# First attention's weight products inside its down projection, and router logits taken from the gate product

**Profile.** How to read it: one execution, slowest core, us unless ns; L and a number is a source line. 1 busy time by engine, 2 the same in 40 slices (tenths; PEclk the granted TensorE clock), 3 DMA queues, 4 the chain that set the end, 5 groups by cost and what they waited for, 6 DMA issues and landing times. The chain is left out here.

```text
span 2395.6 us, 38738 instructions
## 1 busy us (share of the span) xinstructions
PE 2167.9 (90%) x13254; PEld 1919.6 (80%) x13254; DVE 1724.0 (72%) x3559; ACT 1272.2 (53%) x2870; POOL 722.4 (30%) x709
## 2 busy tenths in 40 slices
PE   7999978999999997999979768989998998996896
PEld 6888767989898886888858657878887887886686
DVE  6544546878888886544478668888887887886785
ACT  4333245767677774433245336666665666664442
POOL 3100003323223222100034444444443443442344
PEclk9999978989999998999989979999999999999898
DMA  5000120000000002000020021111111221122001
GB/s 181 1 0 0 43 90 12 0 12 0 11 0 0 1 0 99 1 1 0 3 86 1 11 79 45 44 37 45 45 45 37 52 46 36 45 54 66 5 1 36
DMA packets 40391, 76.04 MB, mean 32 GB/s; under 512 B 12482, under 2 KB 19972, under 8 KB 37124
## 3 DMA queue, kind: packets, MB, share of 16 engines
q1 hardware_dynamic: 40260, 74.33, 11.0%
HBM read 34.99 MB, written 2.10 MB: 15 GB/s over the span
## 5 line engine op out<-in xcount | busy, mean ns | idle before, releaser
L1935 POOL TENSOR_TENSOR mha_swapped<-mha_swapped,mha_sin 128x512 f32<-128x512 f32 x128 | 166.1, 1303 | 319.3 <-DMA mha_swapped<-mha_raw 318.8
L512 ACT ACTIVATE moe_silu<-bank 128x512 f32<-128x512 f32 x112 | 67.1, 599 | 322.4 <-PE bank L63 322.4
L593 DVE TENSOR_TENSOR moe_h<-moe_silu,bank 128x512 f32<-128x512 f32 x112 | 77.0, 688 | 199.6 <-ACT moe_silu L512 199.0
L1939 POOL TENSOR_TENSOR mha_raw<-mha_raw,mha_swapped 128x512 f32<-128x512 f32 x128 | 174.9, 1368 | 138.5 <-DVE mha_raw L1966 138.5
L1035 ACT ACTIVATE mha_core_p<-bank,mha_core_neg_max 128x512 f32<-128x512 f32 (+3 forms) x256 | 133.4, 525 | 115.8 <-DVE mha_core_neg_max L1026 115.8
L61 PE MATMUL bank<-moe_xT_hi,moe_w_hi 128*128 128x512 f32 x448 | 181.0, 404 | 0.0
L62 PE MATMUL bank<-moe_xT_lo,moe_w_hi 128*128 128x512 f32 x448 | 179.6, 401 | 0.0
L63 PE MATMUL bank<-moe_xT_hi,moe_lo 128*128 128x512 f32 x448 | 178.5, 398 | 0.0
L1500 POOL TENSOR_TENSOR mla_q_sin<-mla_q,mla_sin 128x128 f32<-128x128 f32 x128 | 56.3, 460 | 353.0 <-ACT mla_q L1428 352.9
L1046 DVE TENSOR_SCALAR mha_core_p<-mha_core_p,mha_core_inv 128x512 f32<-128x512 f32 (+3 forms) x256 | 156.6, 633 | 6.8
L1073 DVE TENSOR_TENSOR mla_core_pT_lo<-bank,mla_core_pT_hi 128x384 fp32r<-128x384 f32 (+1 forms) x192 | 114.9, 599 | 64.2 <-ACT mla_core_pT_hi L1067 63.5
(11 more groups left out here) (310 smaller groups left out, 7700.9 us busy)
## 6 DMA issues: line engine op xcount, KB each, us to landing
mha_swapped<-mha_raw SPq DMA_DIRECT2D x256, 128.0 KB, 2.2
mha_nat_nat<-in_L_attn_pairs SPq DMA_DIRECT2D x8, 1024.0 KB, 9.5
moe_nat<-in_L_ffn_tiles SPq DMA_DIRECT2D x4, 1536.0 KB, 12.3
moe_nat<-in_L_ffn_tiles SPq DMA_DIRECT2D x4, 1152.0 KB, 9.3
mla_batch<-mla_down SPq DMA_DIRECT2D x4, 640.0 KB, 3.2
x<-in_L_attn_hidden_states SPq DMA_DIRECT2D x4, 512.0 KB, 7.3
mla_nat_o<-in_L_attn_w_o SPq DMA_DIRECT2D x1, 2048.0 KB, 10.9
ffn_nat_g<-in_L_ffn_w_gate SPq DMA_DIRECT2D x2, 1024.0 KB, 7.8
```

What stands on the lines that cost most here:

```text
L593: dve.tensor_tensor(h[n % 2][:], silu[n % 2][:], u_bank[n % 2][:], ALU.mult).then_inc(s_h, 1)
L1935: pool.tensor_tensor(swapped[:, i, :], swapped[:, i, :], sin[:], ALU.mult).then_inc(s_sin, 1)
L1939: pool.tensor_tensor(raw[:, i, :], raw[:, i, :], swapped[:, i, :], ALU.add).then_inc(s_rot, 1)
```

**Timings so far.**

- median of 3 runs: 2399.71 us
- profiled execution, its own time: 2397.57 us
- its span in the trace: 2395.6 us
- TensorE busy: 2167.9 us (90%)
- VectorE busy: 1724.0 us (72%)
- ScalarE busy: 1272.2 us (53%)
- GpSimd busy: 722.4 us (30%)
- first mixture block: about 0 to 289 us
- attention's weight stage: about 289.9 to 331 us
- attention's down projection, up to the first heads: about 331 to 385 us
- TensorE busy, 60 to 120 us (mixture): 59.70 of 60.00 us
- TensorE busy, 360 to 370 us: 5.93 of 10.00 us

**Reference program.**

```python
def moe(x):                                   # x: tokens x 256
    scores = sigmoid(x @ gate_w.T)            # 8 experts
    topk_w, topk_idx = top_k(scores, 2)
    topk_w = topk_w / (topk_w.sum(-1) + 1e-20) * 2.5
    shared = silu(x @ shared_wg.T) * (x @ shared_wu.T) @ shared_wd.T   # width 352
    h = silu(einsum('td,efd->etf', x, exp_wg)) * einsum('td,efd->etf', x, exp_wu)  # 8 x 176
    routed = weighted sum over the two chosen experts of h @ exp_wd
    return shared + routed

def mla(x):                                   # 16 heads
    cq = rms_norm(x @ w_qa.T, q_a_ln_w)       # 192
    q = cq @ w_qb.T                           # per head 128 plain, 64 rotated
    ckv = x @ w_kva.T                         # 64 latent, 64 rotated key
    kv = rms_norm(ckv[..., :64], kv_a_ln_w) @ w_kvb.T     # per head 128 keys, 128 values
    out = softmax(causal((q_plain . k_plain + rope(q_pe) . rope(k_pe)) * scale)) @ v
    return out @ w_o.T

x = x + 0.5 * moe(ln(x)); x = x + mla(ln(x)); x = x + 0.5 * moe(ln(x))
x = x + 0.5 * ffn(ln(x)); x = x + mha(ln(x)); x = x + 0.5 * ffn(ln(x))
```

**Patch.** Mixture blocks: the separate logits product is gone. The shared tile that holds the router's columns now comes first (the host orders the rows so), ScalarE copies its gate product out of PSUM, TensorE turns the copy with four transposes after tile 1's product, and scores, ranking and the gates' transposes come later in the batch: ranking after VectorE's product 1, the gates at tile 3 instead of 2.

First attention: the host lays the weights out so that no weight is transposed on the chip. The down projection's weights are split whole. q's rotated rows are copied and split (ScalarE, GpSimd). The 16 groups of weight products are divided over the four batches of the down projection, with 2 PSUM banks instead of 6; layer norm statistics are made one batch at a time; and the weight stage as a block of its own is gone. ScalarE takes a batch's projection out of PSUM first and squares it later, from SBUF. The output weights load in this block, after the small tables.

```diff
...
 
                 def route(b):
 
-                    pe.wait_ge(x.lo, b * KD + KD)
+                    pe.wait_ge(s_gate_tile, b + 1)
                     for t in range(TB):
-                        for k in range(KD):
-                            last = mm3(pe, misc[:, t * NE:(t + 1) * NE], x.k(k, slice(t * P, (t + 1) * P)),
-                                       tile(ST - 1, up_at("g", k, router)), t == 0 and k == 0, k == KD - 1)
+                        last = pe.transpose(misc[:, t * P:(t + 1) * P], gate_tile[:, t * P:(t + 1) * P], c.ident[:])
                     last.then_inc(s_logits, 1)
 
                 def batch(b, first, last_batch):
                                        tile(n, out_of), n == 0 and t % 2 == 0, n == MT - 1)
                         last.then_inc(s_down, 1)
 
+                    pe.wait_ge(x.lo, b * KD + KD)
                     for n in range(MT):
                         hidden(n)
-                        if n == 2:
+                        if n == 1:
+                            route(b)
+                        if n == ST:
                             pe.wait_ge(s_rank, b * RANK_STEPS + RANK_STEPS)
                             for t in range(TB):
                                 last = pe.transpose(misc[:, t * P:(t + 1) * P], gate[:, t, :], c.ident[:])
                             last.then_inc(s_gTp, 1)
-                        if n == ST:
+                            project(n - 2)
                             pe.wait_ge(s_gTlo, b + 1)
+                            spread(n)
+                            continue
                         spread(n)
                         if n >= 2:
                             project(n - 2)
                         pe.wait_ge(s_h, b * MT + MT - 1)
                         turned(b + 1)
                     project(MT - 2)
-                    if not last_batch:
-                        route(b + 1)
                     project(MT - 1)
 
                 turned(0)
-                pe.wait_ge(s_up_lo, ST)
-                route(0)
                 batch(0, True, False)
...
+                    act.activation(score[:], misc[:].rearrange("p (t c) -> p t c", t=TB)[:, :, router], ACT.Sigmoid).then_inc(s_score, 1)
 
                 def split_up(n):
                     if n in (first for first, _ in CHUNKS):
                     for n in range(MT):
                         act.wait_ge(s_gu, b * MT + n + 1)
                         act.activation(silu[n % 2][:], g_bank[n % 2][:], ACT.Silu).then_inc(s_silu, 1)
+                        if n == 0:
+                            act.activation(gate_tile[:], g_bank[0][:], ACT.Copy).then_inc(s_gate_tile, 1)
+                        if n == ST:
+                            act.wait_ge(s_gTp, b + 1)
+                            act.activation(gT[:], misc[:], ACT.Copy).then_inc(s_gThi, 1)
                         if n >= 1:
                             split_hi(n - 1)
+                        if n == 1:
+                            scores(b)
                         if first and n + ST < MT:
                             split_up(n + ST)
                             split_out(n + ST)
                         if n == ST + 3 and not last_batch:
                             normal(b + 1, lambda t: at(c.x, (b + 1) * TB + t))
-                        if n == 2:
-                            act.wait_ge(s_gTp, b + 1)
-                            act.activation(gT[:], misc[:], ACT.Copy).then_inc(s_gThi, 1)
                     if not last_batch:
                         x.act(act, b + 1)
                     split_hi(MT - 1)
-                    if not last_batch:
-                        scores(b + 1)
 
                 for n in range(ST):
                     split_up(n)
...
                         then(last)
                         assert step[0] == RANK_STEPS
 
-                    route()
                     for n in range(MT):
+                        if n == ST:
+                            dve.wait_ge(s_gThi, b + 1)
+                            dve.tensor_tensor(gT[low, :], misc[low, :], gT[low, :].bitcast(F32), ALU.subtract).then_inc(s_gTlo, 1)
                         product(n)
                         if n >= 1:
                             split_lo(n - 1)
-                        if n == 2:
-                            dve.wait_ge(s_gThi, b + 1)
-                            dve.tensor_tensor(gT[low, :], misc[low, :], gT[low, :].bitcast(F32), ALU.subtract).then_inc(s_gTlo, 1)
+                        if n == 1:
+                            route()
                         if first and n + ST < MT:
...
     def place(self):
-        self.qa, self.kva = self.sb("x", "qa", [P, 2, D]), self.sb("x", "kva", [P, D])
-        self.qn, self.qp = self.sb("q", "qn", [P, H, QLR]), self.sb("q", "qp", [DR, H, QLR])
+        self.at = {}
+        self.x = self.sb("x", "x", [P, KD, QLR + KVLR + DR])
+        self.at["wx_lo"] = self.end
+        self.qn, self.qp = self.sb("q", "qn", [P, H, QLR]), self.sb("q", "qp", [QR, 2, H, DR])
         self.k = self.sb("q", "k", [P, H, KVLR])
-        self.v, self.o = self.sb("o", "v", [P, H, 2, KVLR]), self.sb("o", "o", [P, KD, H * P])
-        qb, kv = (w[n].rearrange("(h r) d -> r h d", h=H) for n in ("w_qb", "w_kvb"))
-        self.loads["x"] = [(self.qa[:, 0, :], w["w_qa"][0:P, :]), (self.qa[0:QLR - P, 1, :], w["w_qa"][P:QLR, :]),
-                           (self.kva[:], w["w_kva"])]
-        self.loads["q"] = [(self.qn[:], qb[0:DN]), (self.qp[:], qb[DN:DQ0]), (self.k[:], kv[0:DN])]
-        self.loads["o"] = ([(self.v[:, :, i, :], kv[DN:2 * DN]) for i in range(2)] +
-                           [(self.o[:], w["w_o"].rearrange("(k p) r -> p k r", p=P))])
+        low = self.end
+        self.end = self.nc.sbuf_usable_end // 32 * 32
+        self.v, self.o = self.sb("o", "v", [P, H, 2, KVLR]), self.sb("o", "o", [P, H, D])
+        self.end = low
+        self.size = self.size_ahead = self.nc.sbuf_usable_end - low
+        self.loads["x"] = [(self.x[:], w["x"])]
+        self.loads["q"] = [(self.qn[:], w["qn"]), (self.k[:], w["k"]), (self.qp[:], w["qp"])]
+        self.loads["o"] = [(self.v[:, :, i, :], w["v"]) for i in range(2)] + [(self.o[:], w["o"])]
...
-            for k in range(KD):
-                d = slice(k * P, (k + 1) * P)
-                groups.append(([(n_qa[:, 0, d], 0), (n_qa[0:QLR - P, 1, d], P), (n_kva[:, d], QLR)],
-                               lambda bank: bank[:, 0:WX], *[x[:, k, :] for x in wx]))
-            for g in range(0, H, 4):
-                for r in range(2):
-                    rows = slice(r * QR, (r + 1) * QR)
-                    groups.append((sum([[(n_qn[:, g + i, rows], n_k[:, g + i, :], i * DL),
-                                         (n_qp[:, g + i, rows], i * DL + KVLR)] for i in range(4)], []),
-                                   lambda bank: bank[0:QR, :], *[x[:, r, g * DL:(g + 4) * DL] for x in wq]))
-            o_first = len(groups)
-            for g in range(0, H, 2):
-                groups.append(([(n_o[:, k, (g + i) * P:(g + i + 1) * P], i * D + k * P) for i in range(2) for k in range(KD)],
-                               lambda bank: bank[:].rearrange("p (i d) -> p i d", i=2), woT[:, g:g + 2, :], None))
-            vo_first = len(groups)
-            for g in range(0, H, 2):
-                groups.append(([(n_v[:, g + i, :, :].rearrange("p m c -> p (m c)"), woT[:, g + i, :], i * D) for i in range(2)],
-                               lambda bank: bank[:].rearrange("p (i d) -> p i d", i=2), wo[0][:, g:g + 2, :], wo[1][0:KVLR, g:g + 2, :]))
...
+        ln = Norm(nc, outer, name + "_ln", c)
+        heads_of = lambda y, r, g, n, cols: y[:, r, g * DL:(g + n) * DL].rearrange("p (h d) -> p h d", h=n)[:, :, cols]
+        groups = []
+        for g in range(0, H, 4):
+            for r in range(2):
+                groups.append(([(n_qn[:, g + i, r * QR:(r + 1) * QR], n_k[:, g + i, :], i * KVLR) for i in range(4)],
+                               lambda bank: bank[0:QR, 0:4 * KVLR].rearrange("p (h d) -> p h d", h=4),
+                               *[heads_of(y, r, g, 4, slice(0, KVLR)) for y in wq]))
+        for g in range(0, H, 2):
+            groups.append(([(n_v[:, g + i, :, :].rearrange("p m c -> p (m c)"), woT[:, g + i, :], i * D) for i in range(2)],
+                           lambda bank: bank[:].rearrange("p (i d) -> p i d", i=2), wo[0][:, g:g + 2, :], wo[1][0:KVLR, g:g + 2, :]))
+        turn = Turn(nc, ctx, name + "_w", c.bank[6:8], groups)
+        PER = len(groups) // B
...
             def _(sp):
+                for part in "xq":
+                    weights.load(sp, part)
+                with nc.allow_non_contiguous_dma(reason="a column of 192 scales"):
+                    sp.dma_start(q_ln[:], w["q_a_ln_w"].rearrange("(r p) -> p r", p=QR)).then_inc(s_rest, 16)
+                sp.dma_start(kv_ln[:], w["kv_a_ln_w"].partition_broadcast(P)).then_inc(s_rest, 16)
```

(163 more changed lines are left out.)

55 lines of the change are left out of this document (3 added, 52 removed).

**Outcome.** Run time went down by 0.85%.

The changed kernel took 2382.51 us (median of 5 runs, 2380.95 to 2385.23) against 2399.96 us on the same chip; the ratio is 0.9915, 95% interval 0.9901 to 0.993, so some 20 us or 0.85% went (17 to 24). The ratio is that of all the runs; the medians are 17.5 us apart, as two of the five runs before took 2408.8 and 2409.7 us. Its profiled execution has a span of 2380.8 us, 14.8 less than before.

The account below looks back on a forecast made before the run. TensorE was taken to bound the mixture blocks, a serial chain through VectorE the attention; 10 us off there plus 1 to 2 us at most here gave 2388 us, 8 times in 10 between 2373 and 2400 us.

Parts of the forecast that it names:

- A batch's router matmuls cost 2.6 us, four transposes 0.5 us and a wait behind them 0.4 us: Mixture blocks: 24 router matmuls go, transposes and project's wait for the last low part come; 1.7 us for six batches.
- the sum: Mixture blocks: 1.7 us off for each of six batches, nothing from each block's first batch; 10 us off.
- The first batch of each mixture block was forecast to give nothing: Mixture blocks: statistics and weight splits ahead of the gates' low part on VectorE use up what the router gives.
- a serial chain of 15.5 to 20 us a batch: First attention: projection, transposes, squares, normalization, last two groups in sequence; 15.5 us a batch, 20 at half clock.
- 61 to 82, or 72 in its middle: Attention: first projection starts at about 304 us, fourth ends between 351 and 372 us, against about 363 us before.
- the last squares: Attention: the last squares, now outside the projection, cost 3 us more.
- The forecast's two cases: Attention chain: 15.5 us a batch, or 20 us with TensorE at half clock.
- Slower was put at 2406 us: Half clock and gate stalls: 10 us lost in attention, 4 us gained in mixture blocks; slower had chance 0.07.

**Why the prediction was right, and where its sizes were off.**

The kernel was forecast at 2388 us, faster, in a range of 2373 to 2400 us; it took 2382.5.

**The main cause.** The time fell above all because TensorE, which is busy 59.7 of 60 us in the mixture blocks, no longer multiplies by the 8 router columns a second time, and no longer runs at half clock for 3.4 us behind some of these multiplications. With the mixture part alone the kernel took 0.9945 of before (interval 0.9923 to 0.9967), 13 us of the whole change's 20. With the 24 router matmuls put back into the whole change, doing nothing of use, it stood at 1.0002 of before, 20.9 us slower than the change: the matmuls themselves take 2.6 us a batch, the first batch of each block hides them in a stall, and five of the other six batches lose another 1.7 us or more at half clock. The attention part alone took 0.996 of before (0.9945 to 0.9975), some 10 us less, of which its trace places 4.6 in the attention.

**A batch's router matmuls cost 2.6 us, four transposes 0.5 us and a wait behind them 0.4 us: 1.7 us gained.** These terms were near: the transposes measured 0.60 us, the wait for the last low part 0.18 to 0.30 us, and the matmuls, put back, 2.6 us. But the sum had no term for the clock. In the kernel before, the granted clock was 0.50 for 3.4 us behind three sets of router matmuls, with TensorE busy; each such stretch costs some 1.7 us, 5.1 us together (an estimate from their lengths), and the changed kernel has none of them. The batches show it: the last batch of the first block, whose router matmuls had stood at the end of the batch before it, gave 0.7 us, as most of one half-clock stretch had lain in it, and the last batch of the second block, which had had none, became 0.5 us longer. The middle batches gave 2.4 and 2.1 us and, in the second block, 2.3 and 2.2. Over eight batches the trace of the change gives 1.6 us each (13.0 us), and that of the mixture part alone 2.0 us (15.9 us). Without the 5.1 us the 13.0 would be some 8; that the forecast's 10 us for these blocks came out near is partly luck.

**The first batch of each mixture block was forecast to give nothing, for statistics and weight splits now stand ahead of the gates' low part on VectorE.** This step missed. The stall is there: in the changed kernel TensorE was busy 2.77 of 5 us from 30 to 35 us, where it had been busy all of them, and then ran at half clock up to 40.7 us:

```profile
30.00:35.00 5.00, 2.77 (x18) 2.46 (x16) 4.81 (x11) 2.54 (x5) 1.45 (x2) 0.88 0.01 2
35.00:40.00 5.00, 3.76 (x10) 2.79 (x9) 4.17 (x12) 0.00 (x0) 1.21 (x2) 0.50 0.01 2
```

But up to the first residual two sets of router matmuls had stood, the batch's own (from 14.37 us on, 5.1 us, at half the pace of the others) and the next one's. The first batch still gave 1.8 and 1.9 us in the two blocks, and 4.3 and 2.3 us in the kernel with the mixture part alone, whose trace has the same stall (1.67 of 5 us busy) but a full clock behind it. The first block's first batch took 85.5 to 85.9 us in the three other kernels with the same mixture code, against 88.0 in this trace and 89.8 before, so 1.8 us is at the low end. The sum of 10 us for the mixture blocks was so 3 us too small, by the trace of the change.

**In the attention the dropped weight stage was forecast to be almost used up by a serial chain of 15.5 to 20 us a batch, leaving 1 to 2 us.** The chain is there: from one projection to the next the batches took 14.5, 19.4 and 18.5 us, against 8.0 to 8.3 before. That it runs through VectorE is shown: with VectorE's low parts ahead of its normalization, and nothing else moved, the stretch from the first block's last residual up to the first row maximum fell from 93.6 to 87.8 us, and the kernel took 0.9873 of before (0.9845 to 0.9902). The size was off: that stretch gave 4.5 us, not 1 to 2. The fourth projection ended about 69 us after the stage's first instructions, where the forecast had 61 to 82, or 72 in its middle; the last squares, outside the projection now, cost 2 us where 3 were set. The chain held one cost that nobody had put into it, GpSimd beside VectorE, 2.1 us in each of two batches; with this GpSimd instruction given to VectorE the stretch takes 90.2 us. The forecast's two cases were a full and a half clock throughout; it lay between them. The granted clock was 0.50 for 27 of the 52 us between the first projection's start and the fourth's, and it fell during each of the three long waits for low parts (5.9, 7.9 and 7.9 us).

**Slower was put at 2406 us, if TensorE stayed at half clock through the chain and the later gates stalled each batch.** Neither came: the granted clock was 0.68 to 0.78 over the three periods, and from 60 to 180 us, past the first batch, TensorE was busy 118.9 of 120 us.

**What stays open.** The attention part alone gave 4.6 us in its trace and 6 to 13 us in timing. Stretches of the same code differ by up to 8.1 us from profile to profile, so single traces can't place the rest. No run shows why the clock fell behind some sets of router matmuls and not behind others, nor how much of the attention's chain is clock and how much is waiting.

**What to carry to other kernels.**

Where one engine is busy all the time, look for work on it that another product already does: columns that ride along in a padded tile need no matmul of their own, and narrow products are dear. 24 matmuls 8 columns wide took 2.6 us, 0.11 us each, where those 256 columns wide just ahead of them started every 0.12 us. Then look at the granted clock behind such work: behind two in three of these sets it was at half for 3.4 us, which cost another 1.7 us. Work taken out of a stage of its own and spread over a loop is only free if its dependent steps don't pass through an engine that has something else queued first: give the in-order engine the step that the next matmul waits for ahead of the one that nobody waits for, and then look what has become late behind it. Before a split is given to GpSimd, look what VectorE does at that moment.

**What the runs showed of the hardware.**

A VectorE multiplication of two SBUF operands (128x256, 0.42 us alone) took 2.56 us, until just behind the end of a GpSimd subtraction of two SBUF operands (3.11 us) that had started ahead of it. This happened in both batches in which they met, in all four kernels with this code, and in neither once VectorE made that subtraction itself, in 1.21 us. The multiplication just before (128x768), which had started 0.05 us ahead of GpSimd's instruction, took its usual 0.96 us. The Trainium skill, "SBUF — State Buffer", section "Who interferes with whom", has this as a rule: a VectorE instruction with two SBUF inputs contends with a GpSimd instruction that reads SBUF, and the loser waits for the whole instruction. The trace agrees: 322.08 plus 2.56 is 324.64 us, and GpSimd's instruction ended at 324.36 us.

TensorE's clock in the weight stage. Before, with the transposes of q's rotated rows between the plain products, the granted clock stayed at 0.50 (1.2 GHz) from 291.1 to 318.4 us though TensorE was busy throughout from 290 us on. After, the same products without transposes between them ran at half clock at first and at full clock (2.4 GHz) from 293.3 us, 4.3 us behind TensorE's first instruction of the stage: eight instructions in 0.89 us, where 24 had taken 3.37 us just before. All 64 took 8.6 us of busy time, against 18.4 before. No run here isolates the transposes as the reason.

TensorE's clock behind narrow matmuls. In the last three batches of the mixture blocks TensorE is busy all but about 1 us of each batch. In the three kernels that multiply for these batches by the router columns, the granted clock fell to 0.50 for 3.4 us (once 6.8) behind 12 of 18 sets of 24 matmuls 8 columns wide; the stretch began between 0.9 us before a set's end and 1.3 us after it. In the four kernels without them it stayed at 1.00 in all 24 of these batches.
